# Graph attention: the probabilities transposed in 32x32 blocks on VectorE and moved between quadrants inside SBUF, in place of TensorE transpositions

### What does this kernel compute?

```python
Q = x @ Wq; K = x @ Wk; V = x @ Wv                 # x: (32, 512, 512)
sc = jnp.einsum('bld,bmd->blm', Q, K) / sqrt(512)
mask = adj == 0
sc = jnp.where(mask, -jnp.inf, sc)
all_inf = jnp.all(mask, axis=-1, keepdims=True)
sc = jnp.where(all_inf, 0.0, sc)
w = jax.nn.softmax(sc, axis=-1)
out = jnp.einsum('blm,bmd->bld', w, V)
y = x + out @ Wo + bo
return layer_norm(y, gamma, beta)                   # eps 1e-5
```

### Which lines change?

The 128x128 transpositions on TensorE, their identity matrix and the reading of their results from PSUM go. For each chunk VectorE transposes probs in blocks of 32x32 into a new tile, blocks. When all four chunks are done, SyncE issues 16 transfers inside SBUF, each of 32 partitions and 513 elements (the 513th is the row's sum of exponentials), from blocks into the tile of p_t_lo. ScalarE reads the moved rows from there for p_t_hi, and VectorE replaces them in place by the low part. The host orders the rows of xT and the rows and columns of adj so that the result of these moves is a transposition; adj is handed over in the layout of its tile. The mask is written over adj_raw, so the adjacency of the next graph is loaded only when the masked scores are done, behind the moves, and VectorE makes the mask later in its order. In the last two graphs the special order of queries, values and transpositions goes. The diff, cut to its core:

```diff
@@ -23,6 +23,10 @@
 P = 128
 EPS = 1e-5
 MASKED = -(2.0 ** 126)
+Q = 32
+QUADS = P // Q
+RUN = 512 + 1
+RUN_ROOM = 512 + 32
 
 
...
+
+        p_t = sb("p_t_hi", [P, R, L], F32R), sb("p_t_lo", [P, R, RUN_ROOM], F32R)
         x_t_raw = sb("x_t_raw", [P, C, L])
         adj_raw = sb("adj_raw", [P, R, L], I32)
-        mask_add = sb("mask_add", [P, R, L])
+        mask_add = adj_raw[:].bitcast(F32)
         probs = sb("probs", [P, R, L])
+
+
+        blocks = sb("blocks", [P, QUADS, RUN_ROOM])
         resid = [sb(f"resid{k}", [P, R, D]) for k in range(2)]
         y = [sb(f"y{k}", [P, R, D]) for k in range(2)]
         gamma_bc = sb("gamma_bc", [P, D])
         beta_bc = sb("beta_bc", [P, D])
         bo_bc = sb("bo_bc", [P, D])
-        ident = sb("ident", [P, P])
...
@@ -152,7 +155,14 @@
                 sp.dma_start(x_t_raw[:], xT[b]).then_inc(xt_loaded, 16)
 
             def load_adj(b):
-                sp.dma_start(adj_raw[:], adj_rows[b]).then_inc(adj_loaded, 16)
+                sp.dma_start(adj_raw[:], adj[b]).then_inc(adj_loaded, 16)
+
+            def move_blocks(b):
+                sp.wait_ge(blocks_ready, STEPS * b + STEPS)
+                for a in range(QUADS):
+                    for q in range(QUADS):
+                        sp.dma_start(p_t[1][Q * q:Q * q + Q, a, :RUN].bitcast(F32),
+                                     blocks[Q * a:Q * a + Q, q, :RUN]).then_inc(pt_moved[a], 16)
 
             def load_x(b, par):
...
@@ -165,8 +175,6 @@
 
             def graph(b, par, ahead=2, behind=True, second=False):
                 if ahead >= 1:
-                    sp.wait_ge(mask_ready, b + 1)
-                    load_adj(b + 1)
                     sp.wait_ge(resid_ready, STEPS * b + STEPS)
                     if behind:
                         sp.wait_ge(y_ready, STEPS * b)
@@ -174,6 +182,10 @@
                 if ahead >= 2:
                     sp.wait_ge(xt_lo, STEPS * b + 2 * STEPS)
                     load_xt(b + 2)
+                move_blocks(b)
+                if ahead >= 1:
+                    sp.wait_ge(masked, STEPS * b + STEPS)
+                    load_adj(b + 1)
                 if behind:
                     store(b - 1, 1 - par, first=second)
 
...
 
-            def transposes(b, half, last=False):
-                if not last:
-                    pe.wait_ge(exp_done, STEPS * b + STEPS)
-                for i in range(R):
-                    if last:
-                        pe.wait_ge(exp_done, STEPS * b + i + 1)
-                    for j in range(R):
-                        done = pe.transpose(half_of(half)[i][:, cols(j)], probs[:, i, cols(j)], ident[:])
-                    done.then_inc(pt_ps, 1)
-
-            def values(b, par, half, free=None, chunks=range(R)):
+            def values(b, par, half, free=None):
                 if free is not None:
                     pe.wait_ge(*free)
-                for m in chunks:
+                for m in range(R):
                     if free is None and m % 2 == 0:
                         pe.wait_ge(q_lo, STEPS * b + m + 2)
                     product(half_of(half)[m], x_t[par], cols(m), m_vo, v_ps)
 
-            def attend(b, par, half, freed=None):
+            def attend(b, par, half, last=False):
                 p_hi, p_lo = p_t
                 v_hi_part, v_lo_part = v[par]
-                if freed is None:
-                    pe.wait_ge(pt_lo, STEPS * b + STEPS)
-                for i in range(R):
-                    if freed is not None:
-                        pe.wait_ge(pt_lo, STEPS * b + i + 1)
-                        pe.wait_ge(freed, STEPS * (B - 1) + i + 1)
+                for i in range(R):
+                    pe.wait_ge(pt_lo, STEPS * b + i + 1)
                     bank = half_of(half)[i]
                     for j in range(R):
-                        if freed is v_lo and i == 0:
+                        if last and i == 0:
                             pe.wait_ge(v_lo, STEPS * b + j + 1)
                         pe.matmul(bank[:], p_hi[:, i, cols(j)], v_hi_part[:, j, :], start=(j == 0), stop=False)
                         pe.matmul(bank[:], p_hi[:, i, cols(j)], v_lo_part[:, j, :], start=False, stop=False)
                         done = pe.matmul(bank[:], p_lo[:, i, cols(j)], v_hi_part[:, j, :], start=False, stop=(j == R - 1))
                     done.then_inc(o_ps, 1)
-
 
             for k in range(2):
                 (a_hi, a_lo), (b_hi, b_lo) = w_part[2 * k], w_part[2 * k + 1]
...
             values(0, 0, 1, free=(m_lo, 2 * C))
-            pe.wait_ge(ident_ready, 1)
 
             def graph(b, par, first=False):
-                scores(b, par, par, first=first)
+                scores(b, par, par, freed=None if first else (v_lo, STEPS * b + STEPS))
                 queries(b + 1, 1 - par, first=first)
-                transposes(b, par)
                 values(b + 1, 1 - par, 1 - par)
                 attend(b, par, par)
 
...
@@ -307,18 +300,12 @@
                 graph(b + 1, 0)
             graph(B - 3, 1)
 
-
-
-            scores(B - 2, 0, 0)
-            queries(B - 1, 1, chunks=early)
-            transposes(B - 2, 0)
-            queries(B - 1, 1, chunks=late)
-            attend(B - 2, 0, 1, freed=q_lo)
-            scores(B - 1, 1, 0, last=True)
-            values(B - 1, 1, 1, free=(y_ready, STEPS * (B - 1)), chunks=early)
-            transposes(B - 1, 0, last=True)
-            values(B - 1, 1, 1, free=(y_ready, STEPS * (B - 1)), chunks=late)
-            attend(B - 1, 1, 1, freed=v_lo)
+            scores(B - 2, 0, 0, freed=(v_lo, STEPS * (B - 2) + STEPS))
+            queries(B - 1, 1)
+            attend(B - 2, 0, 0)
+            scores(B - 1, 1, 1)
+            values(B - 1, 1, 0, free=(y_ready, STEPS * (B - 1)))
+            attend(B - 1, 1, 1, last=True)
 
         @block.scalar
         def _(act):
...
@@ -332,11 +319,11 @@
 
             def exponentials(b, par, half, first=False):
                 if not first:
-                    act.wait_ge(pt_ps, STEPS * b)
+                    act.wait_ge(blocks_ready, STEPS * b)
                 for i in range(R):
                     act.wait_ge(masked, STEPS * b + i + 1)
                     act.activation(probs[:, i, :], half_of(half)[i][:], ACT.Exp, bias=neg_max[:, par, i:i + 1],
-                                   scale=-1.0, accum_out=row_sum[:, par, i:i + 1]).then_inc(exp_done, 1)
+                                   scale=-1.0, accum_out=blocks[:, i, L:L + 1]).then_inc(exp_done, 1)
 
             def normalise(b, par):
                 act.wait_ge(rstd_step, 4 * b + 4)
...
-            def high_pt(b, half):
-                for i in range(R):
-                    act.wait_ge(pt_ps, STEPS * b + i + 1)
-                    high(p_t[0][:, i, :], half_of(half)[i][:], pt_hi)
+            def high_pt(b, i):
+                act.wait_ge(pt_moved[i], MOVED * b + MOVED)
+                high(p_t[0][:, i, :], p_t[1][:, i, :L].bitcast(F32), pt_hi)
 
             for k in range(2 * C):
                 act.wait_ge(w_loaded[k], 32)
                 for w in (2 * (k // C), 2 * (k // C) + 1):
...
-                split_xt(b + 2, par)
-                high_pt(b, par)
-                high_v(b + 1, 1 - par, 1 - par)
+                for i in range(R):
+                    high_pt(b, i)
+                if ahead >= 2:
+                    act.wait_ge(s_ps, STEPS * b + STEPS)
+                    split_xt(b + 2, par)
+                    high_v(b + 1, 1 - par, 1 - par)
 
             graph(0, 0, behind=False)
             with act.Fori(1, B - 3, 2) as b:
@@ -396,11 +379,13 @@
                 graph(b + 1, 0)
             graph(B - 3, 1)
             graph(B - 2, 0, ahead=1)
-            exponentials(B - 1, 1, 0)
+            exponentials(B - 1, 1, 1)
             normalise(B - 2, 0)
-            high_v(B - 1, 1, 1, early)
+            high_v(B - 1, 1, 0, range(R - 1))
             high_pt(B - 1, 0)
-            high_v(B - 1, 1, 1, late)
+            high_v(B - 1, 1, 0, range(R - 1, R))
+            for i in range(1, R):
+                high_pt(B - 1, i)
             for i in range(R - 1):
                 act.wait_ge(last_rstd, i + 1)
                 act.wait_ge(last_scaled, i + 1)
...
@@ -452,14 +437,18 @@
                     dve.wait_ge(v_hi, STEPS * b + m + 1)
                     low(v[par][1][:, m, :], half_of(half)[m][:], v[par][0][:, m, :], v_lo)
 
-            def low_pt(b, half):
-                for i in range(R):
-                    dve.wait_ge(pt_hi, STEPS * b + i + 1)
-                    low(p_t[1][:, i, :], half_of(half)[i][:], p_t[0][:, i, :], pt_lo)
+            def transpose_blocks(b, i):
+                dve.wait_ge(exp_done, STEPS * b + i + 1)
+                dve.transpose(blocks[:, :, :L].rearrange("p q (j n) -> p j q n", n=P)[:, :, :, Q * i:Q * i + Q],
+                              probs[:, i, :].rearrange("p (j q r) -> p j q r", q=QUADS, r=Q)).then_inc(blocks_ready, 1)
+
+            def low_pt(b, i):
```

(114 more changed lines are left out.)

### What did one profiled run look like?

The page is one execution under the profiler, slowest core; times in us unless marked ns, Lnnn a source line. Parts: engine busy times, 40 slices in busy tenths (PEclk is TensorE's granted clock), DMA queues, the critical chain, the costliest instruction groups (busy, mean ns, idle before and its releaser), DMA issues.

```text
span 1494.0 us, 18063 instructions
## 1 busy us (share of the span) xinstructions
PE 1480.3 (99%) x6752; PEld 1225.4 (82%) x6752; DVE 814.9 (55%) x1501; ACT 479.9 (32%) x920; POOL 612.3 (41%) x520
## 2 busy tenths in 40 slices
PE   8999999999999999999999999999999999999998
PEld 6888888888888888888888888888888888888886
DVE  5345554565654555645656545656446555456545
ACT  4223333223332233332233322233322333322323
POOL 1104553335543345533355533455433555334545
PEclk9999999999999999999999999999999999999999
DMA  6222231331322321312322213313223223133111
GB/s 258 73 85 90 80 112 56 112 112 58 111 87 82 112 105 63 112 64 104 112 68 100 104 64 112 112 56 112 76 92 112 80 88 112 56 112 113 57 57 57
DMA packets 58097, 139.43 MB, mean 93 GB/s; under 512 B 2400, under 2 KB 2400, under 8 KB 53984
## 3 DMA queue, kind: packets, MB, share of 16 engines
q1 hardware_dynamic: 58080, 139.21, 26.0%
HBM read 105.64 MB, written 33.55 MB: 93 GB/s over the span
## 4 chain that ended last, share of the span: by engine, by line
PE 99%; DVE 0%; DMA 0%; POOLq 0%; ACT 0%; issue 0%; SPq 0%; POOL 0%
PE bank L218 23%; PE bank L216 23%; PE bank L217 23%; PE bank L273 8%; PE bank L274 8%; PE bank L275 8%; PE bank L249 4%; PE bank L285 1%; PE bank L287 1%; PE bank L286 1%; DMA resid<-in_wkT 0%; DVE y L533 0%; DVE v_lo L412 0%; POOLq L40 0%; DVE y L470 0%; DVE stats L440 0%
## 5 line engine op out<-in xcount | busy, mean ns | idle before, releaser
L555 POOL TENSOR_TENSOR var_eps<-mean_var,eps 128x4 f32<-128x4 f32 x31 | 6.3, 203 | 803.0 <-DVE mean_var L443 803.0
L338 ACT ACTIVATE probs<-bank,neg_max 128x512 f32<-128x512 f32 x128 | 88.3, 690 | 620.7 <-DVE neg_max L435 620.7
L551 POOL TENSOR_TENSOR resid<-resid,bo_bc 128x512 f32<-128x512 f32 x128 | 215.4, 1713 | 35.8 <-DMA resid<-in_x 35.8
L412 DVE TENSOR_TENSOR q_t_lo<-bank,q_t_hi 128x512 fp32r<-128x512 f32 x128 | 85.7, 689 | 254.4 <-ACT q_t_hi L326 254.4
L470 DVE SCALAR_TENSOR_TENSOR y<-bank,row_inv,resid 128x512 f32<-128x512 f32 x128 | 96.0, 750 | 204.9 <-PE bank L275 204.7
L412 DVE TENSOR_TENSOR x_t_lo<-x_t_raw,x_t_hi 128x512 fp32r<-128x512 f32 x128 | 206.8, 1673 | 0.0
L273 PE MATMUL bank<-v_hi,p_t_hi 128*128 128x512 f32 x512 | 202.6, 396 | 0.0
L216 PE MATMUL bank<-m_vo_hi,x_t_hi 128*128 128x512 f32 x512 | 202.1, 395 | 0.0
L274 PE MATMUL bank<-v_lo,p_t_hi 128*128 128x512 f32 x512 | 199.6, 390 | 0.0
L218 PE MATMUL bank<-m_vo_hi,x_t_lo 128*128 128x512 f32 x512 | 199.5, 390 | 0.0
L218 PE MATMUL bank<-x_t_hi,m_qk_lo 128*128 128x512 f32 x512 | 199.4, 389 | 0.0
(11 more groups left out here) (68 smaller groups left out, 2120.8 us busy)
## 6 DMA issues: line engine op xcount, KB each, us to landing
x_t_raw<-in_xT SPq DMA_DIRECT2D x32, 1024.0 KB, 7.3
adj_raw<-in_adj SPq DMA_DIRECT2D x32, 1024.0 KB, 7.4
resid<-in_x SPq DMA_DIRECT2D x32, 1024.0 KB, 5.3
out_y<-y SPq DMA_DIRECT2D x31, 1024.0 KB, 5.1
resid<-in_wqT SPq DMA_DIRECT2D x4, 256.0 KB, 3.8
resid<-in_wkT SPq DMA_DIRECT2D x4, 256.0 KB, 4.2
y<-in_wvT SPq DMA_DIRECT2D x4, 256.0 KB, 5.6
y<-in_wo SPq DMA_DIRECT2D x4, 256.0 KB, 5.9
```

Source lines behind the costliest of these rows:

```text
L412: dve.tensor_tensor(dst, src, high_part.bitcast(F32), ALU.subtract).then_inc(signal, 1)
L551: pool.tensor_tensor(resid[par][:, i, :], resid[par][:, i, :], bo_bc[:], ALU.add).then_inc(resid_ready, 1)
```

### How long did it take before?

| what | before |
|---|---|
| median time of 3 runs | 1495.77 us |
| profiled execution's own span | 1494.0 us |
| PE busy | 1480.3 us, 99% |
| DVE busy | 814.9 us, 55% |
| ACT busy | 479.9 us, 32% |
| POOL busy | 612.3 us, 41% |
| DMA | 139.43 MB, 93 GB/s mean, queue share 26.0% |
| granted TensorE clock | 9 tenths or more in each slice |
| chain that ended last | PE 99% |
| transpositions (L249) | 512, 4% of the chain |
| one matmul of 128x512 on the chain | 0.23 us (most pieces) |

### What was predicted before the run?

TensorE was taken to bound the kernel everywhere (99% of the chain): 1495.8 - 56 for the transpositions + 4 for stalls in the last two graphs = 1444, called 1445 us with some rubbing; range 1438 to 1468.

### What happened to the run time?

Change in run time: -3.7%.

The changed kernel takes 1441.33 us (median of 4 runs, 1440.74 to 1442.21) against 1495.57 us before (4 runs): ratio 0.9632, 95% interval 0.9619 to 0.9646. The change makes it faster by 54 us; 1445 us was forecast.

The account below looks back on a forecast made before the run.

Parts of the forecast that it names:

- TensorE bounds the kernel, and 56 us come off its path: In each of 32 graphs, removing 16 TensorE transpositions saves 1.75 us, 56 us in all, all of it on the path.
- The unproved step: Steady graphs: TensorE, 99% of the chain, gains all time removed; VectorE's slack of 8.7 us before the next scores suffices.
- The moves are hidden: Between scores and attend in steady graphs: blocks ready near 749, moves landed by 760.5, attend near 768, so no stall.
- The block transposition: On VectorE after the last exponential: estimated at 1 to 1.7 us each, from VectorE operations of the same shape.
- p_t_lo from SBUF: VectorE's low parts of p_t, read from SBUF: 1.7 us each instead of 0.6, some 4.3 us more per graph.
- the slack at v_lo: Between VectorE's v_lo and the next scores: 8.7 us before the change, some 4.7 us after, so no steady stall.
- The rival: Moves between quadrants land 16 us after blocks, eating the slack; each 2.2 us beyond costs 66 us: 1510 us; slower 0.11.
- The last two graphs: At the end, only one product of 10.9 us lies between scores and attend: 4 us of stall in all.
- its second part: In the other of the last two graphs, after 2 to 3 us of stall in the first: about 1 us.

### Why was the prediction right, and what it rested on unseen?

**The main cause.** The kernel went from 1495.57 to 1441.33 us; 1445 was forecast. Two things together save the 54 us: TensorE no longer transposes, and VectorE splits the transposed probabilities right behind the queries, before the mask of the next graph and before x_t. Each was tried alone on the kernel before (1495.5 us): with the transpositions left out and the old order it took 1490.1 us; with the transpositions kept and the new order, 1489.2 us; with both, 1432.6 us. With the old order put back, the changed kernel took 1558.6 us: there the mask first waits 6.2 us for an adjacency that is loaded behind the moves, and TensorE's granted clock falls behind the wait that follows from it. The block transpositions and the moves save nothing beyond that; they cost 8.7 us against the 1432.6 us, 4.4 of them in the last two graphs.

**TensorE bounds the kernel, and 56 us come off its path.** This was the forecast's main term, 1.75 us in each of 32 graphs, and its size is near: a steady graph went from 45.51 to 43.63 us, 1.88 less, and with the transpositions put back into the changed kernel it took 1494.2 us. The parts of the 1.88 are 1.78 us for the transpositions (45.30 to 43.52 us with the new order) and 0.20 because attend no longer starts late, less 0.11 that the changed kernel's attend matmuls lose. Over 32 graphs that is 60 us instead of 56.

**The unproved step, and the luck in it.** The forecast read from TensorE's 99% of the chain that nothing stands close behind it, and looked for VectorE's slack at one place only, where the next scores wait for v_lo: 8.7 us. At the other place where TensorE waits for VectorE, attend behind p_t_lo, the kernel before had no slack: p_t_lo ended at 769.39 us and attend began at 769.44. With the transpositions left out and nothing in their place, attend waited 1.7 us for p_t_lo in 29 graphs, and 54 us of the expected gain were gone. The forecast came out right because the diff also moves p_t_lo forward, which it named nowhere as a cause; that part was luck. In the changed kernel p_t_lo's first chunk is 8 us early.

**The moves are hidden.** This step was right, and with margin. The moves were forecast to land 11.5 us after the blocks were ready, and did so to the tenth, by two errors that cancel: an issue took 0.63 us instead of 0.43 to 0.5, and a move of 64 KB landed in 2.0 us instead of the 3.8 us of a 256 KB load. The block transposition took 0.7 us, under the 1 to 1.7 estimated. With 32 transfers in each graph instead of 16 a steady graph stayed at 43.63 us. The Trainium skill, page "DMA: Bandwidth & Descriptors", section "Anatomy of one DMA — SWDGE (gpsimd) path", gives a transfer issued by GpSimd a fixed cost of about 2 us, mostly for the confirmation that the last byte has landed. The 2.0 us of a 64 KB move issued by SyncE here is of that size; what it consists of no run here shows.

**p_t_lo from SBUF.** This was forecast at 1.7 us a chunk and measured at 1.5; the slack at v_lo was forecast at 4.7 us and is 6.4, also because the four x_t_lo took 5.8 us instead of 6.9. The rival, moves so slow that this slack is eaten and each graph stalls, had the wrong price: when twice the transfers brought the last move 10 us later, VectorE still made it, because its x_t_lo operations had slid past GpSimd's work and took 0.62 us each instead of 1.44.

**The last two graphs.** Their loss was forecast at 4 us. From GpSimd's var_eps at 1293.78 us (before) and 1243.41 us (after) to the end are 200.2 and 195.5 us, 4.7 less, where five graphs at 1.88 us should give 9.4: the end costs 4.7 us. But its second part is another than forecast. In the last graph but one attend waits 2.16 us for p_t_lo, within the 2 to 3 us forecast. In the last one TensorE hardly waits; VectorE does. Its outputs need the sums, which come with the last moves, so the reciprocal stands behind all four p_t_lo. The timeline of the changed kernel's end:

```profile
1421.85 0.63 ACT L313 ACTIVATE p_t_hi<-p_t_lo 128x512 fp32r<-128x512 f32 x1 [1.91 <-DMA p_t_lo<-blocks]
...
1419.44 4.71 DVE L397 TENSOR_TENSOR p_t_lo<-p_t_lo,p_t_hi 128x512 fp32r<-128x512 f32 x3
1424.07 0.16 DVE L451 RECIPROCAL row_inv<-p_t_lo 128x4 f32<-128x4 f32 x1
1424.27 0.75 DVE L459 SCALAR_TENSOR_TENSOR y<-bank,row_inv,resid 128x512 f32<-128x512 f32 x1
...
1431.54 0.74 DVE L459 SCALAR_TENSOR_TENSOR y<-bank,row_inv,resid 128x512 f32<-128x512 f32 x1
```

The first bank of the last attend was full at about 1420.9 us, and its output starts 3.4 us later; the four outputs then follow one another every 2.42 us. The last one begins 2.6 us behind the start of TensorE's last matmul (1428.96), where it was 0.4 us before: 2.2 us lost there.

**Left open.** Where the 0.11 us a graph in the changed kernel's attend come from. They lie in its second and fourth chunk, 2.77 us each instead of 2.72, while the first and third are at 2.72; the matmuls with p_t_lo and v_lo average 393 ns, against 389 ns in the kernel without transpositions and with the new order. It isn't the traffic of the moves: twice the transfers left the graph at 43.63 us. The longer rows of p_t_lo and the wait in front of each chunk weren't tried apart.

### What carries over to other kernels?

Where the chain shows one engine at 99%, look at every place where that engine takes something from another one, and read how early it is there. Time taken off the first engine is won only up to the smallest of these margins: here it was nothing at one place (the engine started 0.05 us late) and 8.7 us at the other. When a change both removes work and reorders the rest, try each half alone before the gain is put down to the one that the change is named after.

### What did the runs show of the hardware?

- A VectorE subtraction of 128x512 with both inputs in SBUF took 0.62 us with GpSimd idle. In a row of them beside GpSimd's tensor operations each took 1.7 us, and single ones, in the kernel with 32 transfers, 0.84 to 1.40; with one input in PSUM it took 0.62 us beside them. The Trainium skill, page "SBUF — State Buffer", section "Who interferes with whom", says that a VectorE instruction with two SBUF inputs contends with a GpSimd instruction that reads SBUF, and one with at most one such input, outside the two-port modes, doesn't. Both halves agree with these times.
- The issue of a transfer inside SBUF of 32 rows took SyncE 0.59 us and a gap of 0.04, that of a 256 KB load 0.43 us and a gap of 0.05. With 16 small transfers the issues made up 10.0 of the 11.5 us to the last landing.
- In the changed kernel with the old order 27 of the 30 waits before attend, most of them of 2.2 us, were followed by a stretch at the lower clock, in the graph read closely 3 us at a granted clock of 0.61, then 3 us at 0.82. The one wait of 2.16 us in the changed kernel was followed by 1.00, and so were the 29 waits of 1.7 us in the kernel with its transpositions left out and the old order. The runs don't show what makes the difference.
